# Order of the half copies for the first head group, by pairs of heads

## The edit

Only the order in which one queue issues its 24 copies per batch changes. Before: half 0 of heads 0 to 3, then half 1 of heads 0 to 3. After: half 0 and then half 1 of heads 0 and 1, then half 0 and half 1 of heads 2 and 3. The wait for a half's low term stands ahead of that half's first copy, in the first pair. Both queues, q's and k's, take the new order; counts, sizes and semaphores stay.

```diff
         def place_first(queue, placed, b, which):
 
-            for half in range(HALVES):
-                queue.wait_ge(qk_lo_ready, at(b, QF, 2 * half + which + 1))
-                for hh in range(HG):
-                    place_rows(queue, placed, 0, hh, which, slice(half * BANK, (half + 1) * BANK))
+            for pair in range(HG // 2):
+                for half in range(HALVES):
+                    if pair == 0:
+                        queue.wait_ge(qk_lo_ready, at(b, QF, 2 * half + which + 1))
+                    for hh in (2 * pair, 2 * pair + 1):
+                        place_rows(queue, placed, 0, hh, which, slice(half * BANK, (half + 1) * BANK))
```

## The computation

```python
# layer 1: graph convolution, residual, layer norm
y = jnp.einsum('nm,bmd->bnd', adj, x)
x = _layernorm(x + jnp.einsum('bnd,do->bno', y, weight) + bias)
# layer 2: attention masked by adj, residual, layer norm
q = (x @ Wq + bq).reshape(b, n, H, HD)
k = (x @ Wk + bk).reshape(b, n, H, HD)
v = (x @ Wv + bv).reshape(b, n, H, HD)
scores = jnp.einsum('bqhd,bkhd->bhqk', q, k) / jnp.sqrt(jnp.float32(HD))
scores = scores + (1.0 - adj)[None, None, :, :] * -1000000000.0
attn = jax.nn.softmax(scores, axis=-1)
out = jnp.einsum('bhqk,bkhd->bqhd', attn, v).reshape(b, n, d)
x = _layernorm(x + out @ Wo + bo)
```

## The kernel as it stood

| | |
|---|---|
| median of 3 runs | 1515.66 us (1512.3 to 1519.46) |
| the profiled execution's own time | 1514.68 us |
| its span | 1512.9 us |
| PE busy | 1453.9 us, 96% |
| DVE busy | 1160.8 us, 77% |
| ACT busy | 1092.9 us, 72% |
| POOL busy | 355.8 us, 24% |
| granted TensorE clock, mean | 0.994 |
| q_parts<-probsT, issued by SyncE | 192 copies of 64 KB, median 2.9 us to landing |
| k_parts<-probsT, issued by GpSimd | 192 copies of 64 KB, median 2.7 us to landing |

### Profiler output for the unedited kernel

The page is one execution under the profiler, slowest core; times in us unless marked ns, Lnnn a source line. Parts: engine busy times, 40 slices in busy tenths (PEclk is TensorE's granted clock), DMA queues, the critical chain, the costliest instruction groups (busy, mean ns, idle before and its releaser), DMA issues.

```text
span 1512.9 us, 40079 instructions
## 1 busy us (share of the span) xinstructions
PE 1453.9 (96%) x15936; PEld 1221.8 (81%) x15936; DVE 1160.8 (77%) x2420; ACT 1092.9 (72%) x2002; POOL 355.8 (24%) x549
## 2 busy tenths in 40 slices
PE   7999997999999999999999999999999999999996
PEld 6888886788878887888788878887888878887885
DVE  5544345788879887888698868886888688878886
ACT  4221211699779986998699859985998599868985
POOL 5232430221142114211421142114211421133111
PEclk9999999999999999999999999999999999999998
DMA  6112223700071007200630054003600360026000
GB/s 212 57 56 73 94 83 94 185 2 2 2 192 61 2 2 173 80 2 2 153 100 2 2 132 120 2 2 90 163 2 2 83 170 2 2 64 162 2 2 29
DMA packets 70818, 100.67 MB, mean 67 GB/s; under 512 B 10609, under 2 KB 53233, under 8 KB 70641
## 3 DMA queue, kind: packets, MB, share of 16 engines
q1 hardware_dynamic: 64496, 85.62, 20.9%
q0 software_dynamic: 6144, 12.60, 3.3%
HBM read 31.07 MB, written 16.78 MB: 32 GB/s over the span
## 4 chain that ended last, share of the span: by engine, by line
PE 69%; SPq 5%; ACT 3%; DVE 2%; DMA 2%; issue 1%; POOL 0%; DVEq 0%; POOLq 0%
PE psum L1059 27%; PE psum L1034 19%; PE psum L1080 17%; SPq L622 5%; PE psum L1003 2%; PE psum L994 2%; DMA q_parts<-probsT 2%; ACT probs L790 2%; PE psum L971 1%; PE psum L1066 1%; DVE psum L868 1%; DVE probsT L881 1%; DVE probsT L834 0%; ACT probsT L742 0%; ACT probsT L783 0%
## 5 line engine op out<-in xcount | busy, mean ns | idle before, releaser
L868 DVE CUSTOM_DVE_ANT_0 psum<-psum,mask 128x1024 f32<-128x1024 f32 x512 | 628.7, 1228 | 130.2 <-issue 112.9
L790 ACT ACTIVATE probs<-psum,far 128x1024 f32<-128x1024 f32 x512 | 572.6, 1118 | 61.8 <-DVE far L868 55.4
L1059 PE MATMUL psum<-ident,probs 128*128 128x128 f32 x4096 | 533.0, 272 | 0.5
L1059 PEld LDWEIGHTS psum<-ident,probs 128*128 128x128 f32 x4096 | 472.8, 140 | 68.7 <-issue 21.2
L1034 PE MATMUL psum<-k_parts,q_parts 96*128 96x512 f32 x1024 | 365.9, 438 | 21.9 <-DMA q_parts<-probsT 10.8
L776 ACT ACTIVATE probsT<-psum 128x512 f32<-128x512 f32 x512 | 304.8, 595 | 28.5 <-PE psum L1059 26.6
L1080 PE MATMUL psum<-probsT,v 128*32 128x128 f32 x8192 | 276.7, 276 | 3.1 <-ACT probsT L783 3.1
L881 DVE COPY probsT<-psum 128x512 f32<-128x512 f32 x384 | 260.0, 677 | 0.0
L1080 PEld LDWEIGHTS psum<-probsT,v 128*32 128x32 f32 x8192 | 208.2, 109 | 45.6 <-issue 44.3
L1034 PEld LDWEIGHTS psum<-k_parts,q_parts 96*128 96x128 f32 x1024 | 154.1, 189 | 83.7 <-issue 55.4
L697 POOL TENSOR_TENSOR recip_wide<-recip,ones 128x128 f32<-128x128 f32 x128 | 51.3, 401 | 638.1 <-DVE recip L886 638.1
(11 more groups left out here) (90 smaller groups left out, 1623.6 us busy)
## 6 DMA issues: line engine op xcount, KB each, us to landing
q_parts<-probsT SPq DMA_DIRECT2D x192, 64.0 KB, 2.9
k_parts<-probsT POOLq DMA_DIRECT2D x192, 64.0 KB, 2.7
q_parts<-q_staged SPq DMA_DIRECT2D x96, 128.0 KB, 2.9
k_parts<-x SPq DMA_DIRECT2D x96, 128.0 KB, 2.7
xin<-in_x SPq DMA_DIRECT2D x8, 1024.0 KB, 6.3
x_rows<-h SPq DMA_DIRECT2D x8, 1024.0 KB, 8.5
x<-x_rows SPq DMA_DIRECT2D x8, 1024.0 KB, 7.5
h<-x_rows SPq DMA_DIRECT2D x8, 1024.0 KB, 5.9
```

Source lines behind the costliest of these rows:

```text
L790: act.activation(probs[:, i % 2], slot(i), ACT.Exp, bias=far[:, i:i + 1], scale=-1.0, accum_out=sums[:, i // HG, i % HG:i % HG + 1]).then_ ...
L868: dve.tensor_tensor_reduce(slot(i), slot(i), mask[:, i // HG % NT, :], 1.0, FAR, ALU.add, ALU.min, far[:, i:i + 1]).then_inc(masked, 1)
L1059: ins = pe.transpose(psum[:, ring_bank(kind, i), t * P:(t + 1) * P], probs[:, i % 2, kt * P:(kt + 1) * P], ident[:])
```

## On the chip

The edit hardly moved the run time (+0.26%).

The changed kernel takes 1519.89 us in the median of 20 runs (1514.77 to 1523.36), the kernel before 1515.61 us in 20 runs beside it; the ratio is 1.0026, 95% interval 1.0017 to 1.0035. It is about 4 us slower, where 8 us less had been forecast. The profiled execution took 1518.16 us, its span is 1516.4 us.

A forecast was written before the change was run, and what follows sets the result against it. The prediction took q's row copies to bound each batch's start and TensorE to be the limit after that. It counted 1.0 us gained per batch, eight times, 8 us, giving 1507.5 us with a range of 1502.5 to 1512.5.

The forecast's parts named there:

- The path: At each batch's start TensorE waits for q's row copies, issued by SyncE; 10.8 us of such waits over the run.
- the landing of heads 2 and 3: Copies at issues 21 and 24 keep their places; in the batch read, they land near 588.7 and 590.7 us.
- The early scores: At each batch's start heads 0 and 1 move six issues forward, some 4 us; their scores gain about 0.7 and 1.4 us.
- The mask of step 2: Head 2's mask in the batch read moves from 590.70 to about 589.7 us; 1.0 us per batch was counted.
- The shift: After the batch's start TensorE is the limit, so the 1.0 us gained per batch should carry to its end.
- The way to the slower side: Unchanged landings cancel the gain, last copies land 0.5 us later per batch: 1519.7 us; slower by over 0.5% had chance 0.03.

## Afterwards

### Why the prediction was wrong

The forecast was 1507.5 us, 8 us less than before; the kernel came out about 4 us slower (ratio 1.0026). The path was named rightly, and the step that failed is the landing of heads 2 and 3, which the prediction took as fixed. From 8 us gained to the 3.8 us lost in the profiled pair of runs there are 11.8 us: 4.9 us are missing when head 2 begins, because its copies land later than forecast; 4.9 us more go in the two steps behind it, nearly all in batches where TensorE's clock falls to half after the wait for these copies; 2.0 us go later in the batch. So the late landing took most of the gain, and the half clock, for which the prediction has no term, turned what was left into a loss. Below, a step is one head and one tile of 128 queries; a batch's step 2 is the first of head 2, and how far a kernel is ahead or behind is the start of a step's mask, counted from the batch's first copy of q, against the kernel before, summed over the eight batches of one profiled run of each.

**Main cause: with both queues in the pair order, the copies of heads 2 and 3 land later.** The changed order has each queue place heads 0 and 1 completely and then heads 2 and 3. The prediction said that heads 2 and 3 keep their places as issues 21 and 24 and so their landing times, head 2 at 16.7 us after the first issue in the batch it read. They kept the places, not the times. SyncE's 24 issues take 17.7 us in the mean of the eight batches instead of 16.2; head 2's last copy lands 17.3 instead of 16.4 us after the first issue, head 3's 19.2 instead of 17.8 us. TensorE stands ready by then: in the batch read, head 2's copy landed 17.4 us after the first issue and its score began 0.05 us later. The pair order has both queues read heads 0 and 1 first, whose staged rows fill partitions 0 to 63, and then heads 2 and 3, on partitions 64 to 127; the old order passed over all four heads twice. With q's queue alone in the new order the 24 issues took 16.1 us and the kernel 0.9972 of the time before; with k's alone, 15.7 us. With both in pairs again, but heads 0 and 2 and then 1 and 3, so that each pair lies on both halves, it was 15.7 us too. Holding all attention work back until the copies were done left it at 17.4 us. So it is two queues reading the same 64 partitions at a time, and neither the pairing as such nor the work beside it.

The Trainium skill's page "SBUF — State Buffer", section "Door 1: The DMA port swizzle (why `[64,N]` ≈ `[32,N]`)", says that partitions 0 to 63 reach only eight of the 16 DMA ports of SBUF and 64 to 127 the other eight. The runs agree with that split, by the 17.7 against 15.7 us; they show the partitions' part in it and not the ports themselves.

**The early scores: right, and worth little by themselves.** The prediction expected scores 0 and 1 earlier by 0.7 and 1.4 us, and their masks came 1.7 and 2.1 us earlier per batch. That is more than forecast because the batch it read has short waits, 0.7 us before each of the two scores; in five of the eight batches TensorE waited once, 1.3 to 2.3 us, before head 0's score. But a step's mask can run no earlier than its head lands. The mask of step 2 was forecast 1.0 us earlier per batch and came 0.4 us earlier, 3.1 us in all instead of 8.

**TensorE's clock: not in the prediction.** The waits before the scores of heads 0 and 1, 1.1 to 2.3 us per batch in one piece or two, became one wait before that of head 2, of 1.7 to 2.6 us in seven batches and 3.9 us in the first. About 1.0 us of it is the later landing; how much of the half clock that follows is due to that, and how much to the scores before it having moved forward, was not separated. In four of eight batches a stretch at 1.2 GHz follows that was not there before, 3.4 us each. These batches lose 0.8 to 1.5 us each, 4.7 us in all, between the masks of steps 2 and 4; the other four lose 0.3 us together. With six otherwise useless matmuls in that wait, the changed kernel lost 1.9 instead of 4.9 us between these steps, its mean granted clock was 0.991 to 0.995 instead of 0.985 to 0.990, and it took 1.0013 instead of 1.0026 of the time before.

**The shift does not carry to the end of the batch.** The prediction let it, TensorE being the limit. There is a second path of nearly equal length, through GpSimd: SyncE issues all copies for the second head group and only then loads the next residual; GpSimd adds the bias to it for 4.6 us and is not free for the reciprocals of the fourth query tile. Before the change the addition ended between 0.4 us before and 1.9 us after they were ready. A batch that starts earlier only waits there: the kernel with k's queue alone in the new order was 6.5 us ahead at step 12 and 0.8 us at step 24. With that load issued earlier, the changed kernel with the extra matmuls went from 1.0013 to 0.9976, while the same edit on the kernel before gave 0.9995. In the changed kernel as it stands this path cost about 1.7 us in the profiled run.

**Summed up for the profiled pair of runs:** 3.1 us gained at step 2, 4.9 us lost to step 4 (4.7 of it in the batches with half clock), 1.7 us lost from step 12 to step 24, 0.3 us after that, together 3.8 us; the medians differ by 4.3 us. The way to the slower side that the prediction named, last copies 0.5 us later, had the right place; they were 1.0 and 1.5 us later. That its 1519.7 us is almost the measured 1519.89 is luck: that way had the landings alone bring the loss, and here the half clock and the second path made up much of it. How the concentrated reads lengthen single issues on SyncE's queue was not taken further.

### What to carry to other kernels

When copies are reordered so that the first consumers start sooner, look at which source partitions are in flight at once over all queues, and take the landing time of the last copies as a quantity that the order can change. Here the new order on SyncE's queue alone kept that landing time and took 0.9972 of the time before. Ask also whether the waiting becomes longer in one piece: waits of 0.8 us and less at a batch's start were never followed by half clock in these traces, those of about 2 us often were. And before a gain at a batch's start is carried to its end, look for the next path that is as long, in this case a load queued behind copies that nobody needed yet.

### What the runs showed of the hardware

- A copy of 64 KB within SBUF took 0.59 us to issue on SyncE in most rows of the batch shown, and up to 1.28 us there when both queues read the same 64 partitions. The mean of a trace's 192 issues is 0.63 us before the change, 0.70 after it and 0.61 with pairs on both halves; a single long issue occurs in every order (up to 1.29 us before, 2.14 us with the new order on q's queue alone). The mean packet of GpSimd's queue went from 129 to 144 ns, and to 125 ns when each pair of heads lay on both halves.
- The attention work beside the copies changed little: 17.4 us for the 24 issues with it held back, 17.7 us without. The Trainium skill's page "SBUF — State Buffer", section "🔬 SBUF: two separate sides", says that DMA and engines use separate ports; this run agrees, for the attention work.
- In the changed kernel waits of 3.90, 2.15, 2.60 and 2.51 us were followed by half clock, waits of 2.32, 1.77, 1.73 and 1.68 us were not; in the kernel before one of 2.30 us was, those of 1.94, 1.88, 1.59 and 1.26 us were not. So the length of the wait alone doesn't decide it.
